# First half of a two-layer decoder: cross attention rounds reordered, first norm moved into the next pass, context keys early in two buffers, mask as four 64x64 tiles

## What was changed

Five edits, all in `pass_a`, on every engine's list:

- In a round, the cross attention scores of the next tile and their shift come ahead of the cross attention's weighted sum and its normalising; `attend` of self attention comes ahead of `attend_x`.
- The sum, statistics and scaling that make `x1` go from the end of a pass to the first two blocks of the next one; the transpose of `x1` goes from block 2 to block 3.
- The context's key matmul goes from the tail to round 1 and writes `pd` in place of half of `pc`; its four masked copies go to `kq` or `sq` by turns.
- The input norm's ScalarE part goes from round 3 to after the copy `keep_zxt`, and its transpose writes `pe` in place of half of `pa`.
- The causal mask is laid into `pc` by four 64x64 matmuls of 512 columns in place of two 128x128 ones.

```diff
-        kj = kq[:, 4 * GT:8 * GT].rearrange("p (j n) -> p j n", n=GT)
+        kj = [kq[:, 4 * GT:8 * GT].rearrange("p (j n) -> p j n", n=GT), sq]
...
+                def context_keys():
+                    pe.wait_ge(c_loaded.sem, c_loaded.at(a, 16))
+                    pe.wait_ge(stat1.sem, stat1.at(a, 0))
+                    pe.matmul(pd[:, :], w("xk"), flat(c_in), start=True, stop=True).then_inc(kx_made.sem, 1)
                 def context():
-                    pe.wait_ge(c_loaded.sem, c_loaded.at(a, 16))
-                    pe.wait_ge(s_shifted.sem, s_shifted.at(a, TILES))
                     ctxt = flat(c_in)
-                    pe.matmul(pc[:, 512:1024], w("xk"), ctxt, start=True, stop=True).then_inc(kx_made.sem, 1)
...
-                    if a is not None:
-                        pe.wait_ge(z_kept.sem, z_kept.at(a, TILES))
-                    turn(pa[:, 512:1024], nrm, n_turned)
+                    if x is not None:
+                        pe.wait_ge(r2_ready.sem, r2_ready.at(x, 1))
+                    turn(pe_, nrm, n_turned)
...
-                    for c in range(2):
-                        pe.matmul(pc[:, 512 * c:512 * c + 512], ident16, causal_t, start=True, stop=False,
-                                  skip_group_check=True)
+                    for e in range(2):
+                        for b in range(2):
+                            r = slice(S * e, S * e + S)
+                            pe.matmul(pc[S * b:S * b + S, 512 * e:512 * e + 512], ident16[r, r], causal_t[r, :],
+                                      start=True, stop=False, skip_group_check=True)
...
                     if x is not None:
-                        if p == 2:
+                        if p == 3:
                             turn_x1()
...
                         values(t)
+                    if a is not None and t == 1:
+                        context_keys()
                     if x is not None and t < TILES:
                         turn_x(t)
                     if a is not None and t < TILES:
                         scores(t)
+                    if x is not None and t + 1 < TILES:
+                        scores_x(t + 1)
+                    if a is not None and 1 <= t < TILES:
+                        attend(t - 1)
                     if x is not None and t < TILES:
                         attend_x(t)
-                        if t + 1 < TILES:
-                            scores_x(t + 1)
...
@@ ScalarE @@
                     if x is not None:
-                        if p == 2:
+                        if p == 1:
+                            root(x, stat1, "eps5", lnv, mv, rstd, rstd1)
+                        if p == 3:
                             keep_x1t()
...
                         keep_px(t)
+                    if a is not None and t == 1:
+                        keep_kx()
+                    if a is not None and 1 <= t < TILES:
+                        keep_z(t - 1)
                     if a is not None and t < TILES:
                         exps(t)
-                    if b is not None and t == TILES - 1:
-                        rms_root()
                     if x is not None and t == TILES:
                         keep_zxt()
-                    if a is not None and t >= 1:
+                    if b is not None and t == TILES:
+                        rms_root()
+                    if a is not None and t == TILES:
                         keep_z(t - 1)
-                    if a is not None and t == TILES:
-                        keep_kx()
...
-                if a is not None:
-                    root(a, stat1, "eps5", lnv, mv, rstd, rstd1)
@@ VectorE @@
                         keep_k(p)
-                    if x is not None and p == 6:
-                        shift_x(0)
+                    if x is not None:
+                        if p == 0:
+                            sum_x1()
+                        if p == 1:
+                            norm_apply(x, x1, res, mv, rstd, rstd1, x1_ready)
+                        if p == 6:
+                            shift_x(0)
...
                         shift(t)
+                    if x is not None and t + 1 < TILES:
+                        shift_x(t + 1)
                     if x is not None and t < TILES:
                         keep_zx(t)
-                        if t + 1 < TILES:
-                            shift_x(t + 1)
...
-                    own(dve.tensor_tensor(flat(res), pd[:, :], flat(xb), ALU.add))
-                    norm_stats(res, stats, mv, stat1)
-                    norm_apply(a, x1, res, mv, rstd, rstd1, x1_ready)
```

More of the change, by code:

```diff
@@ L412, in queries_keys @@
                               start=True, stop=True).then_inc(q_made.sem, 1)
-                    if p == 1 and x is not None:
-                        pe.wait_ge(kx_kept.sem, kx_kept.at(x, 1))
                     if p >= 2:
@@ L471, in project @@
                     if t == 0:
-                        pe.wait_ge(stat1.sem, stat1.at(a, 0))
+                        pe.wait_ge(kx_kept.sem, kx_kept.at(a, 1))
                     pe.wait_ge(z_kept.sem, z_kept.at(a, t + 1))
@@ L494, in scores_x @@
                                 last = pe.matmul(pb[S * b:S * b + S, col:col + 256], qg[r, j, at:at + S],
-                                                 kj[r, :, at:at + S], start=True, stop=True)
+                                                 kj[x % 2][r, :, at:at + S], start=True, stop=True)
                     last.then_inc(sx_made.sem, 1)
@@ L553, in pass_a @@
                         project_x()
-                    if a is not None and 1 <= t <= TILES:
+                    if a is not None and t == TILES:
                         attend(t - 1)
-                    if b is not None and t == TILES + 1:
-                        turn_n()
                     if a is not None and t >= 2:
                         project(t - 2)
+                    if b is not None and t == TILES:
+                        turn_n()
             pass_a(0, None, None)
@@ L947, in keep_nt @@
                     act.wait_ge(n_turned.sem, n_turned.at(b, 1))
-                    act.activation(tT[:, :], pa[:, 512:1024], ACT.Copy).then_inc(nt_ready.sem, 1)
+                    act.activation(tT[:, :], pe_[:, :], ACT.Copy).then_inc(nt_ready.sem, 1)
                 def keep_x1t():
@@ L963, in keep_kx @@
                     for j in range(4):
-                        last = act.activation(kj[:, j, :], pc[:, 512:1024], ACT.Identity, scale=k("mask4", j, j + 1),
+                        last = act.activation(kj[a % 2][:, j, :], pd[:, :], ACT.Identity, scale=k("mask4", j, j + 1),
                                               bias=bxkm[:, j:j + 1])
@@ L1433, in shift_x, with sum_x1 @@
                                       ALU.subtract).then_inc(sx_shifted.sem, 1)
+                def sum_x1():
+                    dve.wait_ge(o_made.sem, o_made.at(x, 1))
+                    dve.wait_ge(xb_ready.sem, xb_ready.at(x, 1))
+                    own(dve.tensor_tensor(flat(res), pd[:, :], flat(xb), ALU.add))
+                    norm_stats(res, stats, mv, stat1)
                 def keep_zx(t):
@@ L1473, in pass_a @@
                     norm_stats(x2, statsx, mvx, stat3)
-                if a is not None:
-                    dve.wait_ge(o_made.sem, o_made.at(a, 1))
-                    dve.wait_ge(xb_ready.sem, xb_ready.at(a, 1))
-                    own(dve.tensor_tensor(flat(res), pd[:, :], flat(xb), ALU.add))
-                    norm_stats(res, stats, mv, stat1)
-                    norm_apply(a, x1, res, mv, rstd, rstd1, x1_ready)
                 own.done()
```

## What the kernel has to compute

```python
def attn0(x):                       # 16 heads of 64
    n = x * rsqrt(mean(x * x, -1) + EPS)
    q, k, v = split(n @ W_qkv.T + b_qkv)
    s = where(causal_mask, -inf, einsum('bqhd,bkhd->bhqk', q, k))
    a = softmax(s, axis=-2)         # over the queries
    return einsum('bhqk,bkhd->bqhd', a, v).reshape(..., 1024) @ W_o.T + b_o

def xattn0(x, ctx):                 # 16 heads of 8
    q, k, v = x @ Wq + bq, ctx @ Wk + bk, ctx @ Wv + bv
    a = softmax(einsum('bhqd,bhkd->bhqk', q, k) / sqrt(8), axis=-1)
    return einsum('bhqk,bhkd->bhqd', a, v).reshape(..., 128) @ Wo + bo

x = layernorm(x + attn0(x))         # "x1" in the kernel
x = layernorm(x + xattn0(x, ctx))   # "x2"
x = layernorm(x + ffn0(x))
...                                 # layer 1: attention, cross attention, experts
```

## Baseline

| | before |
|---|---|
| median of three runs | 2904.91 us |
| profiled execution, its own time | 2897.81 us |
| its span in the profile | 2895.7 us |
| mean granted TensorE clock | 0.963 |
| PE busy, share of the span | 2502.5 us, 86% |
| DVE busy | 1808.0 us, 62% |
| ACT busy | 1344.2 us, 46% |
| POOL busy | 585.9 us, 20% |

### Its profile

How to read it: one execution, slowest core, us unless ns; L and a number is a source line. 1 busy time by engine, 2 the same in 40 slices (tenths; PEclk the granted TensorE clock), 3 DMA queues, 4 the chain that set the end, 5 groups by cost and what they waited for, 6 DMA issues and landing times.

```text
span 2895.7 us, 74340 instructions
## 1 busy us (share of the span) xinstructions
PE 2502.5 (86%) x32496; PEld 1580.5 (55%) x32496; DVE 1808.0 (62%) x4229; ACT 1344.2 (46%) x2339; POOL 585.9 (20%) x583
## 2 busy tenths in 40 slices
PE   6989998899988873699899989989989999998995
PEld 3655565566665552365555655555555565555553
DVE  3676667776666662446666666665666666666554
ACT  2444444444444431355544555544545455555451
POOL 1132222222222321221121121121112112112010
PEclk9999999999999985699999999999999999999996
DMA  1000000000000000000000000000000000000000
GB/s 67 9 9 13 9 10 9 9 9 9 9 13 9 9 31 15 4 6 2 9 9 2 9 9 6 4 9 9 1 9 9 2 9 9 2 9 9 6 1 8
DMA packets 29218, 28.22 MB, mean 10 GB/s; under 512 B 1240, under 2 KB 26080, under 8 KB 28512
## 3 DMA queue, kind: packets, MB, share of 16 engines
q1 hardware_dynamic: 28896, 23.47, 2.7%
HBM read 19.27 MB, written 4.19 MB: 8 GB/s over the span
## 4 chain that ended last, share of the span: by engine, by line
PE 55%; DVE 27%; ACT 13%; issue 3%; POOL 0%; DMA 0%; SPq 0%; DVEq 0%; POOLq 0%; ACTq 0%
PE pa L712 5%; PE pa L764 4%; PE pe L805 4%; PE pc L732 3%; PE pa L428 3%; PE pc L685 3%; PE pb L745 3%; PE pc L417 3%; PE pc L447 3%; PE pa L411 3%; PE pb L501 2%; DVE small L1524 2%; DVE st L1588 2%; DVE small L1577 2%; PE pc L665 2%
## 5 line engine op out<-in xcount | busy, mean ns | idle before, releaser
L1332 POOL TENSOR_TENSOR sq<-kt 128x512 f32<-128x512 f32 x128 | 133.2, 1041 | 712.5 <-ACT kt L1085 565.3
L712 PE MATMUL pa<-wts,vblk 128*128 128x512 f32 x512 | 247.2, 605 | 22.5 <-ACT va L1100 22.5
L1252 POOL TENSOR_TENSOR va<-va,small 128x1024 f32<-128x1024 f32 x64 | 121.7, 1902 | 641.6 <-DVE small L1415 641.6
L1606 DVE TENSOR_TENSOR st<-pc,small 128x1024 f32<-128x1024 f32 x128 | 156.2, 1221 | 101.6 <-PE pc L732 87.8
L1661 DVE SCALAR_TENSOR_TENSOR y<-pe,small,y 128x128 f32<-128x128 f32 x448 | 157.1, 351 | 92.6 <-PE pe L805 79.0
L1106 ACT ACTIVATE st<-st,small 128x1024 f32<-128x1024 f32 x128 | 146.8, 1147 | 122.8 <-DVE st L1606 122.8
L805 PE MATMUL pe<-wts,tx 128*128 128x512 f32 x256 | 149.4, 667 | 44.4 <-ACT kq L1043 21.7
L712 PEld LDWEIGHTS pa<-wts,vblk 128*128 128x128 f32 x512 | 90.6, 189 | 146.3 <-issue 96.7
L1100 ACT ACTIVATE va<-pa 128x1024 f32<-128x1024 f32 x128 | 130.2, 1017 | 84.8 <-PE pa L712 84.6
L732 PEld LDWEIGHTS pc<-qt,kt 64*64 64x64 f32 x8192 | 131.1, 134 | 70.3 <-issue 57.9
L938 ACT ACTIVATE st<-st 128x1024 f32<-128x1024 f32 x64 | 67.6, 1057 | 217.0 <-DVE st L1407 217.0
(11 more groups left out here) (232 smaller groups left out, 5413.3 us busy)
## 6 DMA issues: line engine op xcount, KB each, us to landing
x_in<-x SPq DMA_DIRECT2D x16, 256.0 KB, 2.8
c_in<-ctx_t SPq DMA_DIRECT2D x16, 256.0 KB, 2.7
c_in<-ctx SPq DMA_DIRECT2D x16, 256.0 KB, 3.1
out<-zx SPq DMA_DIRECT2D x16, 256.0 KB, 2.4
wts<-weights_a SPq DMA_DIRECT2D x2, 1024.0 KB, 9.2
wts<-weights_b SPq DMA_DIRECT2D x1, 2048.0 KB
wts<-weights_a SPq DMA_DIRECT2D x1, 969.0 KB
wts<-weights_b SPq DMA_DIRECT2D x1, 807.5 KB
```

The source lines that it names most:

```text
L712: last = pe.matmul(pa[:, 512 * h:512 * h + 512], kvt[:, b, :], w("yv", 512 * h, 512 * h + 512), start=True, stop=True)
L1606: dve.tensor_tensor(st[:, b % 2, :].rearrange("p (e a n) -> p e a n", e=2, n=S), pc[:, :].rearrange("p (e a n) -> p e a n", e=2, n=S), by_ ...
```

## Timing with the edit

New time over old: 0.9609, so faster.

The kernel after takes 2789.31 us, median of four runs (2787.68 to 2790.03), against 2902.64 us (2899.05 to 2905.92) for the kernel before on the same chip: a ratio of 0.9609, 95% interval 0.9592 to 0.9626.

A forecast was written before the change was run, and what follows sets the result against it. It took a loop across TensorE, VectorE and ScalarE to pace the rounds, TensorE itself the third. Rounds 1.5, tail 1.8, queries and keys 2.0 make 5.3 us a pass, counted as 5: about 73 us less, 2832 us, range 2802 to 2866.

The forecast's parts named there:

- Queries and keys: Start of a pass: VectorE no longer begins with x1's sum and norm; a 1.3 us wait and some 0.7 behind it go, 2.0 us.
- Rounds: Loop of the rounds: normalising the cross output leaves it, about 0.5 us, and the mask saves 0.25; 1.5 us a pass.
- the second of the three periods: Second of three round periods in a pass: gains 0.5 us, because the peak reduction fills VectorE.
- The third: Third round period, with its projection, bound by TensorE itself: gains 0.25 us.
- Tail: End of a pass: key matmul 0.9 us, fourth mask 0.25, turned input's wait 0.5, input norm 0.2; about 1.8 us.
- The copy of the turned input: Tail: the 2.78 us of key copies no longer stand ahead of it; TensorE's 0.5 us wait for it goes.
- The fourth mask: Tail: the narrower causal mask of the fourth round gives 0.25 us.
- 5 in 14 full passes and a little in the shorter ones: Whole kernel: 5.3 us a pass counted as 5 in 14 full passes, little in shorter ones; about 73 us, 2.5%.
- The forecast's danger: Round 1 key copies (2.78 us) and ScalarE's root (some 2.5 us) could use up the gain; 2912 us; 0.07 slower.

## Looking back

### Why the forecast had the direction and most of the mechanism right, and the size 40 us short

The forecast was 5 us less for each of 14 full passes and about 3 us for the rest, 2832 us. Measured were 2789 us against 2903: 113 us less. By the two profiles (108.5 us between their spans) the full passes gave 95.5 us where 70 were counted, and the rest 13 where 3 were. The missing 40 us are about 18 in the common full pass (6.3 us less where 5 were counted), 7 in full passes of before that were longer than the common one, 10 in the shorter passes, and 5 by which the profiled executions lie closer together than the medians.

**The cause of the gain.** TensorE waits less for VectorE and ScalarE in every pass, and no single edit makes it so. Its waits in a pass fell from about 6.9 to 2.6 us and its busy time by about 2.5, and a pass went from 66.3 to 59.3 us, so waits are 4.3 of the 7.0 us. Undone one at a time in the new kernel the edits cost: the first norm at the start of the next pass 34.2 us, the context's keys early 31.2, the order of the rounds 21.1, the narrow mask 11.9, the later input norm 7.4. That sums to 106 of 113 us; the kernel after was timed apart from these, so each figure may be off by a few us.

**Queries and keys, 2.0 us a pass: right, in part by luck.** The forecast said that VectorE begins a pass's key copies late because the sum and norm of `x1` stand ahead of them. The stretch fell from 18.5 to 16.5 us, and with the norm alone put back it was 18.9 us and TensorE waited 1.8 us for the query copies again. Of the 2.0 us, 1.3 were a wait read from the trace of before; the other 0.7 had no working, and only 0.2 of them is a wait on record, the one for VectorE's copy `kt`, which went too.

**Rounds, 1.5 us a pass: right in mechanism, a little small.** The forecast said that normalising the cross output leaves the loop from one round's transpose of the cross scores to the next, and that the mask halves. The loop lost about that, 0.5 and 0.24 us: it went from 9.19 to 8.46 us. The forecast took the second of the three periods as held by VectorE's peak reduction and counted 0.5; it too became 8.46. In it TensorE had waited 1.6 us a pass for ScalarE's copy `zt` ahead of the value matmuls (14.5 us in nine passes). The change puts that copy ahead of the exponentials, and the wait fell to 5.4 us in ten passes; with the old order put back it was 16.9 us in ten. The forecast does not name it. The third, held by TensorE, lost 0.38 and not 0.25.

**Tail, 1.8 us a pass: too small, a failed step.** It lost 2.5 us. The forecast counted 0.2 for moving the input norm on ScalarE behind the copy `tx`, which the cross projection reads. That wait of the cross projection was 0.8 us in seven of nine passes of before, and it is gone; with the input norm alone put back it was 0.6 us in each of ten passes. With the key matmul's 0.86 us gone too, the cross projection starts 1.74 us sooner after the transpose of the cross output (2.43 us in place of 4.17). The copy of the turned input no longer stops the first query matmul, 0.5 as forecast and 0.2 around it. The fourth mask gave 0.1 us where 0.25 were counted. The forecast's terms sum to 5.3 us a pass, and it rounded them down to 5. Over 14 passes the tail is 10 of the 40 us, the rounds 4 and the rounding 4.

**The other failed step: "5 in 14 full passes and a little in the shorter ones".** It took one pass of 65.6 us for all, and counted the shorter ones as almost nothing. First, the passes of before took 66.3 us on the average: in five of 13 the granted clock had a mean of 0.97, since TensorE fell from 2.4 to 1.2 GHz for a few microseconds behind its longest wait, 2.6 us between rounds 0 and 1. The new kernel has the key matmul in that place and a shorter loop, and none of its full passes dropped. With the keys alone put back in the tail, seven of 14 passes dropped behind a wait of 2.2 us in the same place, at 1.6 us each, some 11 of the 31 us of that edit. Second, the shorter passes are not small: the one without an input norm lacks only that of what the change speeds up, and it lost 6.6 us (its mean clock was 0.98 before and 1.00 after), and in the last one, with cross attention alone, the loop had held the weighted sum too, 1.9 us at its clock, so that each of three rounds fell from 10.68 to 8.76 us (6.1 us with the rest). With the order of the rounds put back the last pass was 5.8 us longer.

**The forecast's danger did not come.** It feared that the key copies in round 1 delay exponentials and values, and that ScalarE's root for the first norm holds back the query copies. The 2.78 us of copies start in round 1 behind `keep_px` and the value matmul behind them waits 0.6 us, but the transpose that closes the loop waits for VectorE and ScalarE's exponential anyway. The late root holds back nothing that shows: between 300 and 900 us TensorE no longer has a wait for the query copies in its list.

**What the forecast did not see and got by luck: the edits need each other.** It added up their terms as if each stood alone. Moving the keys alone in the old kernel took away only 10.4 us, where putting them back in the new one costs 31.2. The matmul's 0.86 us came back as a longer wait for the cross projection's input (0.8 to 1.7 us), and VectorE's scaling slid beside a GpSimd addition and took 3.02 us instead of 1.11, on the path of the next queries. In the full change the scaling takes 3.01 us too, but the input norm and the first norm have moved in ScalarE's and VectorE's lists, and neither cost reaches TensorE. The size of that interaction was measured for the keys only.

### What to carry to other kernels

Price a software pipeline by all of its passes, not by one: read the length and granted clock of each, and look at the first and last ones, where another loop may hold. When a stage is moved, follow what it held back on its engine's list; what starts sooner may run beside something new or only meet the next wait, and an edit that is worth little alone may be worth three times as much once the lists behind it are shorter (10 and 31 us here). A matmul that has to be done anyway can go into TensorE's longest wait.

### What the runs showed of the hardware

- TensorE's clock fell in the midst of a pass, behind a wait of 2.6 us, but in six of the 14 full passes only, though all run the same list. Two stretches of the kernel before (the stretch, its length, busy us and records of PE, PEld, DVE, ACT and POOL, the granted clock, DMA share, GB/s):

```profile
890.41:899.56 9.15, 7.21 (x128) 4.25 (x126) 7.10 (x9) 3.09 (x4) 0.00 (x0) 1.00 0.01 2
899.56:905.66 6.10, 5.45 (x114) 4.34 (x118) 3.19 (x4) 1.62 (x2) 1.90 (x1) 0.72 0.01 3
```

 With the keys back in the tail, the same eight transposes took 1.97 us in a drop and 1.09 outside one. The Trainium skill (TensorE: Matmul & The Clock Gate, "What's actually happening") says that the throttled clock, 1.2 GHz, is the default and that activity releases it to 2.4 GHz; the two durations agree with these two levels. Every drop in the full passes of these runs followed a wait of 1.8 us or more: 2.6 in the kernel before, 2.2 with the keys back in the tail, 1.8 for the query copies with the keys moved alone (2.7 in its first full pass) and with the first norm back, 2.0 in the first full pass with the old order in the rounds. The waits of 2.6, 2.2 and 1.8 us stood in other passes too, without a drop. With the old order two waits of 1.7 us a pass, counted from 300 to 900 us, brought none, nor did waits of up to 1.3 us in the kernel after. So the length of a wait alone does not decide it, and what does stays open.
- Four VectorE scalings of 128x128 float32 from and to SBUF took 1.11 us alone and 3.02 us beside a 2.26 us GpSimd addition over 128x1024. The Trainium skill (Advanced Engine Details and Errata, "Mode Summary") says that VectorE's second SBUF port is shared with GpSimd, so that two-port VectorE instructions and GpSimd's block each other; the trace agrees, at 1.9 us lost, though the profile does not tell whether the scalings ran as two-port instructions.
- Four 64x64 fp16 matmuls of 512 columns lay down the same mask as two 128x128 ones in 0.24 us less: VectorE begins on the self scores 2.44 us after the start of the transposes ahead of them, in place of 2.68.
